# A graph network on one core: a sixth looked-up tile in its second layer, split terms written in their own order, a block of columns moved to ScalarE

## Chip, cores and metric

One core of a Trainium2 chip runs the whole kernel. The metric is the device time of one execution in microseconds; three runs were taken before the change. The profile is of a further execution.

## The reference

Four graph layers one after another on 3125 nodes with 16 channels and 100000 edges, sorted by destination. Each one normalises the node rows, cuts them at zero, computes a message for every edge from the rows of its two ends, and sums the messages by node:

```python
h = jnp.maximum(_layernorm(x, axis=-1), 0.0)
x = x + _L0_gnn_ref(h, edge_index, ...)        # two-sided reflections of both ends
h = jnp.maximum(_layernorm(x, axis=-1), 0.0)
x = x + _L1_gnn_ref(h, src, dst, edge_weight)  # w * xi * xj / (5 + 0.9 xi + 0.1 xj), summed by src
h = jnp.maximum(_layernorm(x, axis=-1), 0.0)
x = x + _L2_gnn_ref(h, edge_index, 0, ...)     # h[row] * norm, summed by col
h = jnp.maximum(_layernorm(x, axis=-1), 0.0)
x = x + _L3_gnn_ref(h, edge_attr_16, ...)      # a matrix for each edge, times h[src], summed by dst
```

## The kernel before

The layers are numbered `n` = 0 to 3 in the code; the text calls them first to fourth. The edges lie in 800 tiles of 128. A chunk is 16 tiles (`CT`), a layer has 50 chunks, and `s`, the chunk's parity, chooses between two buffers of most things. Each engine has its own program, and semaphores tie them; loops run over pairs of chunks (`PAIRS`), so the order of the work is written out by hand, engine by engine.

**Where the rows of the edges' sources come from.** For 16 - `PT[n]` tiles of a chunk POOL gathers them from a table in memory, one indirect DMA for each tile (L658), after a copy of the indices (L648). The last `PT[n]` tiles are looked up on TensorE. `SyncE` (SP) loads the low and high digit of every source node, spread over 112 partitions (L524, L533, L541). `columns` (L1463, in it L1470) compares the low digits with each of `B` = 4 blocks of row numbers on VectorE (DVE). `pick` (L2103) multiplies these columns with the split table (`q` = 0 for its high part, 1 for its low part). The looked-up tiles go in units of up to four (`UNITS`). `keep_high` (L1475) zeroes on DVE what has another high digit, and `fold_unit` (L2119) sums the partitions that are left, a matmul for each tile and `q`. ScalarE (ACT) copies the folded rows to where the gathers put theirs (L939, L968).

In the second layer (`PT` = 5) a unit of four and a unit of one are looked up; the unit of one uses a quarter of the bank `p_folded[s]`. In the third (`PT` = 12) there are three units of four.

**Sums by source (first and second layer).** A message is split into two or three parts of 16 bits: in the first layer by ACT (`parts0`, L769, the first part) and DVE (`split_message`, L1595, the rest), in the second by DVE (`split3`, L1141: part 0, remainder, part 1, part 2). Each part lies as channel by tile, since `weigh` (L1137) and the matmuls want it so, while the message lies as tile by channel:

```python
parts = [part_b[:, q].rearrange("p c t -> p t c") for q in range(3)]
c.link(v.tensor_copy(parts[0], msg), lambda: meanwhile(5))
```

So these instructions run through a tile's channels first: they read in a row and write 16-bit elements 32 bytes apart. `weigh` spreads a part over seven groups of nodes, DVE and ACT make onehots of the low digit (L1119, L788 to L810), and TensorE multiplies both (`scatter_group`, L1919).

**Second layer, one chunk.** DVE (`chunk1`, L1687): the next chunk's columns, the message, `split3` with onehots, weighing and `keep_high` of unit 1 between its steps, then `keep_high` of unit 0, the last weighing, `s_stat`. TensorE (`layer1`, L2133): wait for `s_stat`, half of the scatter, the picks of the chunk after the next, the other half, the folds.

**First layer.** ACT (`ahead0`, L894, and `parts0`): squares, `parts0`, then `pack` (L880: copies out of the gather buffer, which free it, and out of `wide`), on which TensorE's transposes wait (`mlp0`, L1971). After every 10 chunks DVE scans a block of sums by destination (`scan_block`, L1550).

**Third layer.** No messages: the rows go straight to `wide`. DVE (`chunk2`, L1739) alternates `keep_high` of three units with the next chunk's four columns; ACT copies the gathered rows (L964), which frees the gather buffer, and the folded ones (L968). Scans as above.

Of the kernel before, what the change touches and what calls it, by code (L numbers as in the profile page):

```python
# [5 lines left out]
ALU = mybir.AluOpType  # L6
# [8 lines left out]
C = 16  # L15
E = 100000
EP = 128
# [27 lines left out]
PT = {0: 3, 1: 5, 2: 12, 3: 4}  # L45
# [42 lines left out]
def gnn_program(nc, x, src, dst, edge_attr, edge_weight, w1_0t, b1_0, w2_0t, b2_0,  # L88
# [17 lines left out]
    with ExitStack() as ctx:  # L106
# [210 lines left out]
        s_ohs = sem("s_ohs")  # L317
        s_turned = sem("s_turned")
# [72 lines left out]
        def unit_masked(n, u, s):  # L391

            o, tiles = UNITS[n][u]
            if n == 1:
                return part_of(prod16, s * 8 * EP if u == 0 else (2 * 8 + s * 2) * EP, (2, tiles * EP))
            return part_of(prod16, u * 8 * EP, (2, tiles * EP))
# [4 lines left out]
        def unit_picked(n, u, s):  # L401
            if n == 1 and u == 1:
                return p_folded[s][0:NP, 2 * EP:4 * EP].rearrange("p (q w) -> p q w", q=2)
            return picked[n][u if n == 2 else s][0:NP, :, 0:UNITS[n][u][1] * EP]

# [21 lines left out]
        def _(sp):  # L427
# [62 lines left out]
            def sorted_order():  # L490
# [250 lines left out]
        def _(act):  # L741
# [27 lines left out]
            def parts0(i2, ends_of):  # L769
# [3 lines left out]
                for d in ends_of:  # L773
                    last = nc.scalar.activation(part_h[:, 0, d].rearrange("p c t -> p t c"), m[:, :, d, :], ACT.Copy)
# [96 lines left out]
            def sorted_order():  # L871
# [86 lines left out]

                act.sem_inc(s_gfree[2], 2)
                act.sem_inc(s_put_in[2], 2)  # L960
                with act.Fori(0, PAIRS) as i:
                    for s in range(2):
                        act.wait_ge(s_gat[2][s], (i + 1) * ((CT - PT[2]) * 16))
                        nc.scalar.activation(wide[:, bass.ds(i * (2 * CT) + s * CT, CT - PT[2]), :],  # L964
                                             gat[:, s, 0:CT - PT[2], 0:C], ACT.Copy).then_inc(s_gfree[2], 1)

                        act.wait_ge(s_folded[2], (2 * i + s + 1) * UN[2] + RING[2])
                        nc.scalar.activation(wide[:, bass.ds(i * (2 * CT) + (s * CT + CT - PT[2]), PT[2]), :],  # L968
                                             p_folded[s][0:EP, 0:PT[2] * C].rearrange("p (t c) -> p t c", c=C),
                                             ACT.Copy, scale=1.0 / SCALE16).then_inc(s_put_in[2], 1)  # L970
# [21 lines left out]
        def _(dve):  # L992
# [424 lines left out]
            def sorted_order():  # L1417
# [45 lines left out]
                def columns(n, i, s, chunk, blocks):  # L1463
# [8 lines left out]
                    if blocks[-1] == B - 1:  # L1472
                        last.then_inc(s_oht[n], 1)

                def keep_high(n, s, chunk, u):  # L1475
# [5 lines left out]
                    v.scalar_tensor_tensor(unit_masked(n, u, s),  # L1481
                                           digits_of(n, s)[:, 1, o * EP:(o + tiles) * EP].unsqueeze(1)
                                           .to_broadcast((NP, 2, tiles * EP)),
                                           row_high[:, 0:1], unit_picked(n, u, s), ALU.is_equal, ALU.mult
                                           ).then_inc(s_masked[n], 1)
# [924 lines left out]
```

## Time and profile before

| | |
|---|---|
| median of 3 runs | 3448.83 us (3445.82 to 3449.4) |
| the profiled execution, its own time | 3448.05 us |
| its span in the profile | 3446.2 us |
| busy: TensorE matmuls, VectorE, ScalarE, GpSimd | 2705.8, 2779.3, 1208.5, 2284.3 us |
| the costliest group: POOL's gathers L658, 1800 times | 1873.1 us |

A row of the profile gives a busy time and the idle time ahead of it with what ended it ("<-"). TensorE's matmuls are pipelined, so a row's time reaches a little into the next one's; on DVE and ACT a row's last tenth lies beside the next row's start. The share of the whole span says little here, since the four layers have different limits; each is read by its own stretch: about 266 to 1230 us, 1230 to 2090, 2110 to 2510 and 2620 to 3400.

### The profile page before, as it was taken

How to read it: one execution, taken by the hardware profiler on the slowest of the kernel's cores; microseconds unless marked ns; L12 is line 12 of the kernel's file. 1: busy time of each engine (PE TensorE's matmuls, PEld its weight loads, DVE VectorE, ACT ScalarE, POOL GpSimd, SP SyncE). 2: the span in 40 equal slices, each digit the busy share in tenths (PEclk: the TensorE clock that was granted, in tenths of full speed). 3: DMA queues.
4: the chain of work that ended last, by engine and by line, in shares of the span. 5: the costliest groups of instructions: out<-in, count | busy, mean ns of one | idle time of the engine just before them, and what ended most of it. 6: DMA issues, size and time to landing. Idle time of an engine off the chain costs nothing. (4 is left out here: it accounts for less than half of the span.)

```text
span 3446.2 us, 55150 instructions
## 1 busy us (share of the span) xinstructions
PE 2705.8 (79%) x15942; PEld 2134.5 (62%) x15942; DVE 2779.3 (81%) x5714; ACT 1208.5 (35%) x2268; POOL 2284.3 (66%) x2358
## 2 busy tenths in 40 slices
PE   5519989898999804999999996888847888879892
PEld 5507777676777604888888884444415666656661
DVE  8757989888797829999999996888825898888883
ACT  0005656565564403666666662000001211212220
POOL 0277777777676267777777773655534777777774
PEclk8557999999998957999999998999956999999896
DMA  3031111111111022222111112333301221211211
GB/s 115 9 109 17 19 32 18 31 18 33 15 18 30 18 53 75 25 24 26 25 24 26 24 21 57 110 111 109 95 18 35 38 49 36 55 46 41 49 36 24
DMA packets 154215, 147.75 MB, mean 43 GB/s; under 512 B 62464, under 2 KB 136198, under 8 KB 150973
## 3 DMA queue, kind: packets, MB, share of 16 engines
q1 hardware_dynamic: 85628, 123.39, 12.4%
q0 software_dynamic: 68544, 23.89, 6.7%
q8 instruction: 16, 0.26, 0.0%
q14 instruction: 27, 0.21, 0.0%
HBM read 117.10 MB, written 30.02 MB: 43 GB/s over the span
## 5 line engine op out<-in xcount | busy, mean ns | idle before, releaser
L658 POOL DMA_INDIRECT gat<-table,istage x1800 | 1873.1, 1041 | 585.4 <-issue 493.7
L1919 PE MATMUL p_ends<-onehot,stat_m 128*112 128x448 bf16 x4000 | 975.2, 398 | 43.7 <-DVEq L1719 32.9
L1919 PEld LDWEIGHTS p_ends<-onehot,stat_m 128*112 128x112 bf16 (+1 forms) x4000 | 889.9, 305 | 109.4 <-issue 82.8
L1119 DVE TENSOR_SCALAR onehot<-iota_lo,lstage 128x448 bf16<-128x448 f16 x1000 | 360.3, 373 | 95.3 <-PE p_ends L1919 95.2
L658 POOL DMA_INDIRECT gat<-table2f,istage x200 | 208.3, 1042 | 149.1 <-ACT wide L964 95.0
L853 ACT ACTIVATE hid<-p_pair,b1c 128x512 f32<-128x512 f32 x200 | 126.5, 684 | 497.1 <-PE p_pair L2249 497.1
L2115 PE MATMUL p_pair<-stat_m,tabs 112*112 112x512 f16 x800 | 196.7, 390 | 62.8 <-DVE stat_m L1470 62.8
L1999 PEld LDWEIGHTS p_pair<-w,hid 128*128 128x128 f32 x1600 | 209.8, 205 | 50.5 <-issue 48.8
L788 ACT ACTIVATE ea<-iota_lo,lstage 128x448 f16<-128x448 f16 x200 | 122.1, 658 | 331.9 <-PE p_ends L1919 266.1
L1470 DVE TENSOR_SCALAR stat_m<-onehot,row_lo 112x1536 f16<-112x1536 f16 (+1 forms) x400 | 185.9, 516 | 44.3 <-DVE wide L1827 25.7
L1999 PE MATMUL p_pair<-w,hid 128*128 128x32 f32 x1600 | 216.3, 287 | 0.0
L2271 PE MATMUL p_pair<-w2t,hid 128*128 128x256 f32 x800 | 208.6, 406 | 5.3 <-DVEq L1816 5.0
L2271 PEld LDWEIGHTS p_pair<-w2t,hid 128*128 128x128 f32 x800 | 154.7, 201 | 38.4 <-DVEq L1816 14.8
L2012 PE MATMUL p_ends<-stat_m,tabs 112*119 112x384 f16 x400 | 85.3, 363 | 117.9 <-DVE stat_m L1470 117.4
L707 POOL DMA_INDIRECT starts<-rows,first_edge x56 | 58.6, 1046 | 174.5 <-DVEq L1441 142.9
L2115 PEld LDWEIGHTS p_pair<-stat_m,tabs 112*112 112x112 f16 x800 | 98.4, 133 | 121.2 <-issue 70.9
L1481 DVE SCALAR_TENSOR_TENSOR prod<-onehot,row_high,p_pair 112x1024 f16<-112x1024 f16 x100 | 127.7, 1277 | 54.7 <-PE p_pair L2115 48.8
L1137 DVE TENSOR_TENSOR stat_m<-part_b,hmask_s 128x1792 bf16<-128x1792 bf16 x150 | 162.8, 1086 | 1.7
L717 POOL DMA_INDIRECT last_rows<-running,last_edge x84 | 79.6, 947 | 125.7 <-DMA running<-wide 101.1
L2317 PE MATMUL p_ends<-stat_m,tabs 112*112 112x512 f16 x400 | 105.2, 409 | 54.2 <-DVE stat_m L1470 54.2
L758 ACT ACTIVATE hid<-p_pair,b1c 128x512 f32<-128x512 f32 x150 | 97.2, 682 | 127.4 <-PE p_pair L1987 127.4
L2012 PEld LDWEIGHTS p_ends<-stat_m,tabs 112*119 112x119 f16 x400 | 58.0, 150 | 132.0 <-issue 92.6
(330 smaller groups left out, 5361.5 us busy)
## 6 DMA issues: line engine op xcount, KB each, us to landing
onehot<-digits_t SPq DMA_DIRECT2D x100, 336.0 KB, 4.0
gat<-table,istage POOLq DMA_INDIRECT x1800, 2.4
running<-wide SPq DMA_DIRECT2D x15, 1280.0 KB, 4.7
stat_m<-starts SPq DMA_DIRECT2D x10, 1600.0 KB, 6.4
onehot<-digits_t SPq DMA_DIRECT2D x50, 224.0 KB
stat_m<-digits_t SPq DMA_DIRECT2D x50, 178.5 KB
starts<-wide SPq DMA_DIRECT2D x1, 8000.0 KB, 23.5
packed<-digits_t SPq DMA_DIRECT2D x25, 280.0 KB, 4.3
```

The source lines that it names most:

```text
L658: pool.indirect_dma_start(row(s, t, d), None, table, bass.IndirectOffsetOnAxis(istage[:, s, d, t:t + 1], 0)).then_inc(landed[s], 16)
L788: last = nc.scalar.activation(far[j][:, q, :], iota_lo[:, :], ACT.Abs, bias=lstage[:, s, 0, t:t + 1], scale=-1.0)
L853: nc.scalar.activation(hid[:, j, :], p_hid[j % 2][:, 0:4 * EP], ACT.Relu, bias=b1c_3[:, 0:1]).then_inc(s_hs[3], 1)
L1119: row = v.tensor_scalar(onehot_row(4, g, 0, k), iota_lo[0:EP, :], lstage[:, s, 0, t:t + 1], None, ALU.is_equal)
L1137: return v.tensor_tensor(out2.rearrange("p (h c) t -> p h c t", h=H), part.unsqueeze(1).to_broadcast((EP, H, C, CT)), mask.unsqueeze(2).to ...
L1470: last = v.tensor_scalar(oht[n][:, s, b, :], digits_of(n, s)[0:NP, 0, :], row_lo[:, b:b + 1], None, ALU.is_equal)
L1481: v.scalar_tensor_tensor(unit_masked(n, u, s), digits_of(n, s)[:, 1, o * EP:(o + tiles) * EP].unsqueeze(1) .to_broadcast((NP, 2, tiles * EP)),
L1919: last = te.matmul(acc, masks[:, s, q, :, g * og + k], onehot_row(ring, g, d, k), start=False, stop=False, skip_group_check=True)
L1999: last = te.matmul(p_ab[s][0:EP, t * 2 * C:(t + 1) * 2 * C], hid[:, j, q * EP:(q + 1) * EP], w2_0[:, :], start=False, stop=True, skip_grou ...
L2012: last = te.matmul(p_picked0, tabs_r[:, k % B, k // B, :], oht[0][:, s, k % B, :], start=k == 0, stop=k == 2 * B - 1)
L2115: last = te.matmul(unit_picked(n, u, s)[:, q, :], tabs[:, b, q, :], oht[n][:, s, b, o * EP:(o + tiles) * EP], start=b == 0, stop=b == B - 1)
L2271: last = te.matmul(p_w[j % banks][0:EP, u * OO:(u + 1) * OO], hid[:, j // 2, at:at + EP], w2t_3[:, :, :].rearrange("k o i -> k (o i)"), st ...
```

## The change

- `PT[1]` goes from 5 to 6: the second layer gathers ten tiles and looks up six. Its unit 1 now has two tiles. For it both table parts are summed in the same bank (`summed`): one accumulation over `q` and `b`, one `keep_high` that writes 32-bit values, and a fold of one 32-bit matmul for each tile with `fold_z`.
- `split3`, `split_message` and `parts0` run through a channel's tiles first: they write their 16-bit parts in a row and read the message (and `split3` its 32-bit remainder, which it also writes so) with steps of 128 bytes.
- In the third layer the last of the four blocks of columns is made by ACT (`column2`) as relu(1 - |digit - row|), in two instructions through `away`. It stands ahead of the previous chunk's copies in ACT's queue. `pick` of unit 0 waits for it too (`s_column`). The low digits are loaded again after the pick of unit 0 that read the columns (`s_picked[2]`), no longer after DVE's columns alone.

```diff
-PT = {0: 3, 1: 5, 2: 12, 3: 4}
+PT = {0: 3, 1: 6, 2: 12, 3: 4}
...
         def unit_masked(n, u, s):
             o, tiles = UNITS[n][u]
+            if n == 1 and u == 1:
+                return prod[:, :, :, :].rearrange("p t a c -> p (t a c)")[0:NP, (8 + 2 * s) * EP:(8 + 2 * s + tiles) * EP]
...
         def unit_picked(n, u, s):
             if n == 1 and u == 1:
-                return p_folded[s][0:NP, 2 * EP:4 * EP].rearrange("p (q w) -> p q w", q=2)
+                return p_folded[s][0:NP, 2 * EP:(2 + UNITS[1][1][1]) * EP]
...
+        def summed(n, u):
+            return n == 1 and u == 1
...
-                        sp.wait_ge(s_oht[2], 2 * i + s - 1)
+                        sp.wait_ge(s_picked[2], (2 * i + s) * UN[2] + 1)
...
-                    last = nc.scalar.activation(part_h[:, 0, d].rearrange("p c t -> p t c"), m[:, :, d, :], ACT.Copy)
+                    last = nc.scalar.activation(part_h[:, 0, d], m[:, :, d, :].rearrange("p t c -> p c t"), ACT.Copy)
...
+                away = packed16[0:NP, 0:PT[2] * EP]
+                def column2(i, s, chunk):
+                    act.wait_ge(s_lob[2][s], (i + 1) * 16)
+                    act.wait_ge(s_picked[2], (chunk + 1) * UN[2])
+                    act.wait_ge(s_column, chunk + 1)
+                    nc.scalar.activation(away, digits_of(2, s)[0:NP, 0, :], ACT.Abs, bias=row_lo[:, B - 1:B],
+                                         scale=-1.0).then_inc(s_away, 1)
+                    act.wait_ge(s_away, chunk + 1)
+                    nc.scalar.activation(oht[2][:, s, B - 1, :], away, ACT.Relu, bias=ones[0:NP, 0:1],
+                                         scale=-1.0).then_inc(s_column, 1)
...
+                column2(0, 0, 0)
+                with act.Fori(0, PAIRS - 1) as i:
+                    column2(i, 1, 2 * i + 1)
+                    rows2_of(i, 0)
+                    column2(i + 1, 0, 2 * i + 2)
+                    rows2_of(i, 1)
...
-                parts = [part_b[:, q].rearrange("p c t -> p t c") for q in range(3)]
-                c.link(v.tensor_copy(parts[0], msg), lambda: meanwhile(5))
-                c.link(v.tensor_tensor(mt[:, :, 0, :], msg, parts[0], ALU.subtract), lambda: meanwhile(6))
-                c.link(v.tensor_copy(parts[1], mt[:, :, 0, :]), lambda: meanwhile(7))
-                c.link(v.tensor_tensor(parts[2], mt[:, :, 0, :], parts[1], ALU.subtract), lambda: meanwhile(8))
+                parts = [part_b[:, q] for q in range(3)]
+                across = msg.rearrange("p t c -> p c t")
+                rest = mt[:, :, 0, :].rearrange("p c t -> p c t")
+                c.link(v.tensor_copy(parts[0], across), lambda: meanwhile(5))
+                c.link(v.tensor_tensor(rest, across, parts[0], ALU.subtract), lambda: meanwhile(6))
+                c.link(v.tensor_copy(parts[1], rest), lambda: meanwhile(7))
+                c.link(v.tensor_tensor(parts[2], rest, parts[1], ALU.subtract), lambda: meanwhile(8))
...
-                    v.tensor_tensor(part_h[:, 1, 0].rearrange("p c t -> p t c"), m[:, :, 0, :],
-                                    part_h[:, 0, 0].rearrange("p c t -> p t c"), ALU.subtract).then_inc(s_split0, 1)
+                    v.tensor_tensor(part_h[:, 1, 0], m[:, :, 0, :].rearrange("p t c -> p c t"), part_h[:, 0, 0],
+                                    ALU.subtract).then_inc(s_split0, 1)
...
-                        columns(2, i_next, 1 - s, chunk + 1, (2, 3))
+                        columns(2, i_next, 1 - s, chunk + 1, (2,))
...
+                if n == 2 and u == 0:
+                    pe.wait_ge(s_column, chunk + 2)
...
+                        if summed(n, u):
+                            to, begin, end = unit_picked(n, u, s), q == 0 and b == 0, q == 1 and b == B - 1
...
+                    if summed(n, u):
+                        last = te.matmul(to, masked[:, k * EP:(k + 1) * EP], fold_z[:, 0:C], start=True, stop=True)
```

`rows2_of` holds the two copies of the old loop (L964, L968) unchanged. Three places show what the engines now have in their queues.

TensorE in the second layer's loop, odd chunk: `hid` and `tabs` are the columns and the split table of a pick, `fold` and `prod` those of a fold. Before:

```order
L2115 MATMUL p_xt<-hid,tabs 112x128 [waits s_masked1]
L2115 MATMUL p_xt<-hid,tabs 112x128 x7
L2115 MATMUL p_pair<-hid,tabs 112x512 [waits s_masked1,s_put_in1,s_oht1]
L2115 MATMUL p_pair<-hid,tabs 112x512 x7
...
L2129 MATMUL p_xt<-fold,prod 128x16 [waits s_put_in1,s_masked1]
L2129 MATMUL p_xt<-fold,prod 128x16
L2129 MATMUL p_xt<-fold,prod 128x16 [waits s_put_in1,s_masked1]
L2129 MATMUL p_xt<-fold,prod 128x16 x7
```

and now:

```order
L2158 MATMUL p_xt<-hid,tabs 112x256 [waits s_masked1]
L2158 MATMUL p_xt<-hid,tabs 112x256 x7
L2158 MATMUL p_pair<-hid,tabs 112x512 [waits s_masked1,s_put_in1,s_oht1]
L2158 MATMUL p_pair<-hid,tabs 112x512 x7
...
L2173 MATMUL p_xt<-fold_z,prod 128x16 [waits s_put_in1,s_masked1]
L2173 MATMUL p_xt<-fold_z,prod 128x16
L2176 MATMUL p_xt<-fold,prod 128x16 [waits s_put_in1,s_masked1]
L2176 MATMUL p_xt<-fold,prod 128x16 x7
```

The picks of unit 1 are twice as wide, and its folds are two with `fold_z`; the number of matmuls and their places are as before.

ACT in the third layer's loop, the even half: `onehot` is the digits' buffer, `stat_m` the columns, `packed` the place of `away`. Before:

```order
L964 ISA [waits s_gat2_0]
L964 ACTIVATE wide<-gat 128x64
L967 ISA
L968 ISA [waits s_folded2]
L968 ACTIVATE wide<-p_e 128x192
```

and now:

```order
L974 ISA [waits s_lob2_1]
L976 ACTIVATE packed<-onehot,row_lo 112x1536 [waits s_column,s_picked2]
L979 ACTIVATE stat_m<-packed,ones 112x1536 [waits s_away]
L984 REGISTER_ALU
L985 ISA [waits s_gat2_0]
L985 ACTIVATE wide<-gat 128x64
L988 ISA
L989 ISA [waits s_folded2]
L989 ACTIVATE wide<-p_e 128x192
```

Two instructions of 1536 elements and their waits now stand ahead of the copy that frees the gather buffer.

## Rows read from the trace of the kernel before

**Rows 1.** Stretches in three layers: us; PE, PEld, DVE, ACT, POOL busy; clock; DMA.
```profile
400.00:800.00 400.00, 364.40 (x2043) 296.73 (x2043) 358.00 (x936) 235.11 (x440) 310.89 (x309) 0.97 0.16 24
1400.00:1700.00 300.00, 275.66 (x1488) 247.15 (x1488) 279.75 (x554) 190.60 (x338) 236.65 (x238) 0.95 0.21 25
2150.00:2450.00 300.00, 243.47 (x1891) 148.95 (x1890) 257.54 (x328) 20.64 (x78) 181.30 (x199) 0.96 0.36 107
```
**Rows 2.** Timeline, first layer, ACT and PE: start, us, instruction, idle before and releaser.
```profile
620.84 1.31 ACT L774 ACTIVATE part_h<-m 128x256 f16<-128x256 f32 x1
...
622.84 0.33 PE L1975 MATMUL p_xt<-identity,packed 128*128 128x128 f32 x1 [1.01 <-ACT packed L885]
```
**Rows 3.** Lines L883 and L884 of ACT: ns min/median/max, first and last start.
```profile
L883 ACT ACTIVATE packed<-gat x50: 407/696/728, 250.8 to 1153.7; 128x256 f32<-128x256 f32 x50
...
L884 ACT ACTIVATE rs<-gat x50: 208/223/255, 251.1 to 1154.3; 128x16 f32<-128x16 f32 x50
```
**Rows 4.** Timeline of POOL, first layer: first gathers of chunks 3 and 49.
```profile
268.54 0.94 POOL L658 DMA_INDIRECT gat<-table,istage  x1 [0.30 <-issue]
...
1122.83 0.94 POOL L658 DMA_INDIRECT gat<-table,istage  x1 [0.30 <-issue]
```
**Rows 5.** Waits of POOL between those two: us in total, times, longest.
```profile
POOL gat L658 <- ACT rs L884: 32.1, 20, 11.5
```
**Rows 6.** Timeline of DVE, first layer: one of the scans.
```profile
838.14 7.19 DVE L1554 TENSOR_TENSOR_SCAN wide<-same,tail,wide  x16
```
**Rows 7.** Timeline of DVE, second layer: the four instructions of split3 and a weighing.
```profile
1971.67 0.71 DVE L1144 CAST part_b<-m 128x256 bf16<-128x256 f32 x1
...
1972.42 0.63 DVE L1145 TENSOR_TENSOR mt<-m,part_b 128x256 f32<-128x256 f32 x1
...
1974.21 0.74 DVE L1146 CAST part_b<-mt 128x256 bf16<-128x256 f32 x1
...
1975.36 1.27 DVE L1147 TENSOR_TENSOR part_b<-mt,part_b 128x256 bf16<-128x256 f32 x1
...
1976.64 1.08 DVE L1137 TENSOR_TENSOR stat_m<-part_b,hmask_s 128x1792 bf16<-128x1792 bf16 x1
```
**Rows 8.** Line L1258 of DVE, the first step of every chunk's message.
```profile
L1258 DVE TENSOR_SCALAR mt<-gat x50: 273/284/293, 1327.6 to 2071.2; 128x256 f32<-128x256 f32 x50
```
**Rows 9.** Timeline of PE, second layer; the last row is from the fourth.
```profile
1964.77 5.38 PE L1919 MATMUL p_ends<-onehot,stat_m 128*112 128x448 bf16 x24 [0.32 <-DVEq L1719]
1969.98 0.61 PE L2115 MATMUL p_xt<-hid,tabs 112*112 112x128 f16 x8
...
1977.25 0.39 PE L1925 MATMUL p_ends<-zeros 1*112 1x448 bf16 x1
1978.98 0.45 PE L2129 MATMUL p_xt<-fold,prod 112*128 112x16 f16 x10 [1.33 <-DVE prod L1481]
1980.24 6.85 PE L1919 MATMUL p_ends<-onehot,stat_m 128*112 128x448 bf16 x24 [0.81 <-DVEq L1719]
...
3257.77 1.08 PE L2325 MATMUL p_xt<-fold_z,prod 112*128 112x32 f32 x8
```
**Rows 10.** Timeline of DVE and PE, third layer, one chunk.
```profile
2317.35 1.28 DVE L1481 SCALAR_TENSOR_TENSOR prod<-onehot,row_high,p_pair 112x1024 f16<-112x1024 f16 x1 [1.00 <-PE p_pair L2115]
...
2320.80 1.14 DVE L1470 TENSOR_SCALAR stat_m<-onehot,row_lo 112x1536 f16<-112x1536 f16 x2
...
2322.07 1.93 PE L2115 MATMUL p_pair<-stat_m,tabs 112*112 112x512 f16 x8 [0.76 <-DVE stat_m L1470]
...
2324.13 1.28 DVE L1481 SCALAR_TENSOR_TENSOR prod<-onehot,row_high,p_pair 112x1024 f16<-112x1024 f16 x1 [1.00 <-PE p_pair L2115]
```
**Rows 11.** Line L1876 of DVE, a copy of weights that turns two axes.
```profile
L1876 DVE COPY w2t<-w2s x1: 353/353/353, 142.2 to 142.2; 128x256 f32<-128x256 f32 x1
```
**Rows 12.** Groups of ACT by shape: xcount, busy us, mean ns, idle before.
```profile
L788 ACT ACTIVATE pr<-iota_lo,lstage 128x448 f16<-128x448 f16 x200 | 121.1, 652 | 0.0
...
L964 ACT ACTIVATE wide<-gat 128x64 f32 x50 | 12.6, 252 | 19.4 <-DMA gat<-table2f,istage 17.2
```

More of the change, by code:

```diff
@@ L317, in gnn_program @@
         s_ohs = sem("s_ohs")
+        s_away = sem("s_away")
+        s_column = sem("s_column")
         s_turned = sem("s_turned")
@@ L393, in unit_masked @@
             o, tiles = UNITS[n][u]
+            if n == 1 and u == 1:
+                return prod[:, :, :, :].rearrange("p t a c -> p (t a c)")[0:NP, (8 + 2 * s) * EP:(8 + 2 * s + tiles) * EP]
             if n == 1:
-                return part_of(prod16, s * 8 * EP if u == 0 else (2 * 8 + s * 2) * EP, (2, tiles * EP))
+                return part_of(prod16, s * 8 * EP, (2, tiles * EP))
             return part_of(prod16, u * 8 * EP, (2, tiles * EP))
@@ L959, in sorted_order @@
                 act.sem_inc(s_gfree[2], 2)
                 act.sem_inc(s_put_in[2], 2)
[L961 to L970, printed above, removed]
+                act.sem_inc(s_column, 1)
@@ L971, in sorted_order @@
+                column2(0, 0, 0)
[4 more added lines that the diff above has]
+                    rows2_of(i, 1)
+                column2(PAIRS - 1, 1, CHUNKS - 1)
+                for s in range(2):
+                    rows2_of(PAIRS - 1, s)
                 hidden2(sorted_step)
@@ L1471, in columns @@
                                                ALU.is_equal)
-                    if blocks[-1] == B - 1:
+                    if blocks[-1] == (B - 2 if n == 2 else B - 1):
                         last.then_inc(s_oht[n], 1)
@@ L1480, in keep_high @@
                     dve.wait_ge(s_folded[n], chunk * UN[n] + units_done(n, u))
[L1481 to L1485, printed above, removed]
+                    high = digits_of(n, s)[:, 1, o * EP:(o + tiles) * EP]
+                    if not summed(n, u):
+                        high = high.unsqueeze(1).to_broadcast((NP, 2, tiles * EP))
+                    v.scalar_tensor_tensor(unit_masked(n, u, s), high, row_high[:, 0:1], unit_picked(n, u, s),
+                                           ALU.is_equal, ALU.mult).then_inc(s_masked[n], 1)
                 def split_rows0():
@@ L1758, in scan2 @@
                     scan_block(Chain(dve, s_chain[2], o * 2).link, o)
-                columns(2, 0, 0, 0, range(B))
+                columns(2, 0, 0, 0, range(B - 1))
                 with dve.Fori(0, LAG) as i:
@@ L2114, in pick @@
                     for b in range(B):
-                        last = te.matmul(unit_picked(n, u, s)[:, q, :], tabs[:, b, q, :],
-                                         oht[n][:, s, b, o * EP:(o + tiles) * EP], start=b == 0, stop=b == B - 1)
+                        if summed(n, u):
+                            to, begin, end = unit_picked(n, u, s), q == 0 and b == 0, q == 1 and b == B - 1
+                        else:
+                            to, begin, end = unit_picked(n, u, s)[:, q, :], b == 0, b == B - 1
+                        last = te.matmul(to, tabs[:, b, q, :], oht[n][:, s, b, o * EP:(o + tiles) * EP],
+                                         start=begin, stop=end)
                 last.then_inc(s_picked[n], 1)
@@ L2127, in fold_unit @@
                 for k in range(tiles):
-                    for q in range(2):
-                        last = te.matmul(p_folded[s][0:EP, (o + k) * C:(o + k + 1) * C],
-                                         masked[:, q, k * EP:(k + 1) * EP], fold[:, :], start=q == 0, stop=q == 1)
+                    to = p_folded[s][0:EP, (o + k) * C:(o + k + 1) * C]
+                    if summed(n, u):
+                        last = te.matmul(to, masked[:, k * EP:(k + 1) * EP], fold_z[:, 0:C], start=True, stop=True)
+                    else:
+                        for q in range(2):
+                            last = te.matmul(to, masked[:, q, k * EP:(k + 1) * EP], fold[:, :],
+                                             start=q == 0, stop=q == 1)
                 last.then_inc(s_folded[n], 1)
```

8 lines of the change are left out of this document (added).

## The prediction

> **What bounds the kernel now.** I read the busy time by stretches first, then each layer's timeline, then single lines and groups for prices. A chunk is 16 edge tiles; every layer here has 50. The change touches three layers, and each has another limit [rows 1]: in the second VectorE (DVE) is busy 279.75 of 300 us, in the first DVE and TensorE (PE) some nine tenths, in the third nothing is full.
>
> *First layer.* PE goes round without a gap but one: before each chunk's transposes it waits 1.01 us for ScalarE's (ACT) last `packed` copy [rows 2]. Ahead of that copy ACT does `parts0` (L774), 1.31 us for 256 elements. It delays more than itself: the copy right behind it (L883) takes 0.70 in the median and 0.41 at the least [rows 3]. GpSimd (POOL) is as near the edge. From chunk 3 to chunk 49 its first gathers are 854.3 us apart, and before any gather it idles 0.30 at the least [rows 4]. In that stretch it waited 32.1 us for ACT to free a buffer, 20 times [rows 5], so 26.1 more than those 0.30, and (854.3 - 26.1) / 46 = 18.0 us a chunk is its own pace: 13 gathers and a copy. ACT's copies that free the buffer average (1154.3 - 251.1) / 49 = 18.4 [rows 3]. The waiting follows the scans, in each of which DVE does nothing else for 7.19 us [rows 6].
>
> *Second layer.* Its 50 chunks start (2071.2 - 1327.6) / 49 = 15.18 us apart [rows 8]. DVE runs one instruction behind the other. PE needs less: 5.21 us for the first half of the scatter, 7.28 for two picks and the second half, 0.3 to the folds, 0.45 for them, 13.3 in all; it stands idle 1.33 before the folds and 0.81 behind them [rows 9]. For about a tenth of the time its clock is at the 1.2 GHz level (granted mean 0.95 [rows 1]); a first half that meets this takes 6.85 instead of 5.38 [rows 9]. POOL is full there too: 236.65 busy and 238 times about 0.30 make up the 300 us [rows 1, 4].
>
> *Third layer.* A closed ring: `keep_high` of unit 0, two columns, `keep_high` of unit 1, two columns, then the next chunk's pick, which PE cannot begin before the columns are there (0.76 us idle, released by DVE), then `keep_high` again (1.00 idle, released by PE). From 2317.35 to 2324.13 that is 6.78 us [rows 10].
>
> **The change, part by part.**
>
> *Terms in their own order.* The four DVE instructions of `split3` take 0.71, 0.63, 0.74 and 1.27 us, 3.35 together [rows 7]. The three slow ones write two-byte elements 32 bytes apart; the one of 0.63 only reads them so. After the change those three write in a row and read four-byte elements 128 bytes apart. The nearest row reads 256 four-byte elements 64 bytes apart and writes them in a row, in 353 ns [rows 11]. The lower bound is the same count read in a row, 284 ns [rows 8]; the upper is no gain. I take 0.35 for the two casts, and 0.6 for the last, which has two sources, as the 0.63 has. That second one now reads and writes its remainder with steps. The scans do both with steps of 64 bytes, 16 of 160 elements in 7.19 us [rows 6], 2.8 ns an element, so 256 cost at most 0.75; I leave it at 0.63. A onehot follows each of the others, so I count from start to start: a cast with its onehot goes from 0.75 to 0.52, twice, and the last from 1.28 (1975.36 to 1976.64) to 0.78. That takes 0.95 us a chunk off DVE's path, between 0.1 and 1.3.
>
> In the first layer the same turn takes some 0.6 off DVE's `split_message`, which is beside PE's work and is worth nothing there, and makes ACT's `parts0` a read with steps and a write in a row. ACT reads 16 elements 160 bytes apart in 0.223 us [rows 3], so steps cost it little: 0.4 to 0.7 instead of 1.31, and with the copy behind it 0.6 to 0.8 less ahead of PE's transposes. PE's gap all but closes. What is late next is POOL, which does not change: at 18.0 its last chunk begins at 268.54 + 46 x 18.0 = 1096.5, 26 us earlier. Then the last copy, now 31.5 us behind that gather (1154.3 - 1122.83), may come up to 10 sooner, as ACT no longer lags. The stalls after the scans will still block POOL now and then. I take 26 of the 36; bounds 8 and 36.
>
> *Sixth tile in the second layer.* POOL issues 10 gathers a chunk instead of 11, 1.3 us less, so it leaves the bound (13.9). On DVE four columns grow from 640 to 768 elements. In the third layer two of 1536 take 1.14 [rows 10], so 4 x 128 more cost at most 0.19; I take 0.13. `keep_high` of unit 1 still covers 256 elements (two tiles once, not one tile twice): nothing. On PE the eight picks of unit 1 are 128 columns wider: 1024 columns at the scatter's rate (24 x 448 in 5.21 us) cost 0.5. Its fold becomes two four-byte products for two two-byte ones; four such take 1.08 us in the fourth layer [rows 9], so +0.45. PE: 13.3 + 0.95 = 14.25. The load of the digits grows by a fifth, starts when the masks are done and has most of a chunk; ACT's copy of the looked-up rows grows by 16 elements: both stay hidden as long as a chunk lasts 14 us.
>
> DVE: 15.18 - 0.95 + 0.13 = 14.36; PE 14.25; POOL 13.9. Three engines within half a microsecond: I take 14.4, so 49 x 0.78 = 38 us. Bounds: 5 if DVE gains only the 0.1 or PE's low clock stays, 54 if PE alone bounds it at 14.1.
>
> *A column on ACT in the third layer.* DVE builds three of four; the ring loses half of 1.14, I count 0.53. ACT makes the fourth in two instructions of 1536, ahead of the two copies by which POOL's buffer and the looked-up bank come free. From 64 elements in 252 ns to 448 in 652 [rows 12], 1.05 ns an element, one takes 1.8, both with their waits 3.8. ACT's own ring is then pick 1.95, fold 0.2, copy 0.3, column 3.8: 6.25, level with DVE's 6.78 - 0.53. The Trainium skill ("VectorE: DVE Perf Modes", section "The TRN2 errata — SBUF-src ops pay a fixed extra latency per instruction") gives ScalarE 224 cycles and one per element from SBUF; by that estimate one takes 1.47 and ACT's ring is 5.6, clear of DVE's. The copies now stand about 4 us later in ACT's queue; two gather buffers give POOL two rings, 12.5, for that and four gathers of 1.3. On the queue of SP the low digits' load waits for a pick instead of the columns, but it stands behind the high digits' load anyway. 49 x 0.53 = 26, less 2 for the first chunk, which waits for ACT: 24. Bounds: 5 more time (ACT late) and 30 less.
>
> **The sum.** 26 + 38 + 24 = 88 off the profiled execution's 3448.05, which lies 0.8 under the median of the runs: 3361 for the median. About 0.2% (7 us) is what a measurement of this kernel can tell from no change.
>
> **Rivals.**
>
> *Steps cost alike, read or written (slower).* The price may lie in the step itself, on whichever side. Then the casts stay at 0.7 and the last at 1.27, the remainder, now stepped on both sides, rises by 0.64, the columns add 0.13: 0.77 x 49 = 38 more in the second layer, nothing in the first, 24 less in the third: 3463. It decides against the change in that layer once the four instructions come to more than 3.22. The Trainium skill ("SBUF — State Buffer", section "Door 1: The DMA port swizzle (why `[64,N]` ≈ `[32,N]`)") says that every access that goes to a new 16-byte line pays a penalty, which the new reads all do. Against it speak the 353 ns of the stepped copy, and the 0.63, which reads with steps at half the price of the write [rows 7, 11]. 7%.
>
> *PE takes the second layer over.* If its share of low clock stays with 0.95 us more work in every chunk, it loses half of a tenth of the time, 0.75 a chunk, and needs 15.0: the layer gains 8 and the time is 3391. For it: PE has only 0.1 to spare. Against: the low clock comes where PE stands idle 1.33 and 0.81, and that shrinks. 13%.
>
> *POOL's waits stay in the first layer.* If the stall behind each scan still blocks the buffer as long, some 5 are won there: 3382. 12%.
>
> *ACT becomes the third layer's bound.* If its time goes with the elements, from the 652 ns alone, one instruction is 2.24, its ring 7.1, and the layer gains nothing: 3385 to 3392. 11%.
>
> **How the numbers follow.** The forecast has 57%, its own range 3328 (36 + 54 + 30 off) to 3380. The three rivals that lose only a part lie at 3382 to 3392, one with half of another beside it at 3405; beyond that is the slower one, and below 3328 hardly anything. So 3328 to 3405. Faster by over 0.2% (below 3442) 0.91, within it 0.02, slower 0.07.
>
> **What would show it.** In the profile after: the casts near 0.35 and the last of `split3` near 0.6; chunk to chunk 14.4 in the second layer with PE's granted clock near 1; `parts0` under 0.7, POOL's first gathers 18.0 apart, and ACT waiting for them; the third layer's ring at 6.25 with ACT's two instructions under 1.9 each. The forecast is wrong if the four instructions stay above 3.2, or if the second or third layer keeps its pace.

## The result, and the profile of the changed kernel

The changed kernel takes 3357.74 us (median of 4 runs, 3341.10 to 3368.14) beside 3448.45 for the kernel before on the same chip: ratio 0.9734, 95% interval 0.9683 to 0.9784. That is 91 us less; 3361 was forecast. The four runs lie in two pairs, 3341.10 and 3347.36, and 3368.11 (the profiled execution) and 3368.14, so that the median is a time near which no run lies; the experiments show why.

Its stretches, as in [rows 1] (us; TensorE, its weight loads, VectorE, ScalarE, GpSimd busy; granted clock; DMA):

```profile
400.00:800.00 400.00, 376.04 (x1996) 304.01 (x1995) 343.65 (x918) 217.95 (x429) 295.00 (x303) 0.91 0.16 23
1400.00:1700.00 300.00, 293.08 (x1602) 268.81 (x1601) 274.74 (x585) 199.16 (x353) 240.02 (x227) 0.99 0.18 30
2100.00:2400.00 300.00, 259.79 (x1988) 156.99 (x1987) 250.42 (x318) 149.12 (x166) 177.24 (x209) 0.95 0.40 118
```

In the second layer TensorE is now busy 293 of 300 us at almost the full clock, and VectorE's share fell; which engine sets this layer is read behind the experiments. In the first layer the clock is lower than before, 0.91 for 0.97.

**First layer.** ScalarE's `parts0` and the copies behind it by line (ns min/median/max), TensorE's wait before its transposes and, beside the scan at 467.65, before a pick, and GpSimd's wait for ScalarE between 269 and 1109 us, the stretch that [rows 5] covers:

```profile
L783 ACT ACTIVATE part_h<-m x50: 640/674/697, 283.6 to 1166.0; 128x256 f16<-128x256 f32 x50
L892 ACT ACTIVATE packed<-gat x50: 407/420/440, 251.9 to 1138.0; 128x256 f32<-128x256 f32 x50
```
```profile
453.00 0.66 PE L2012 MATMUL p_xt<-identity,packed 128*128 128x128 f32 x4 [0.48 <-ACT packed L894]
...
477.60 2.81 PE L2049 MATMUL p_ends<-stat_m,tabs 112*119 112x384 f16 x8 [7.21 <-DVE stat_m L1507]
```
```profile
POOL gat L667 <- ACT rs L893: 36.1, 7, 11.2
```

`parts0` halved (1.31 to 0.67), the copy went from 0.70 to 0.42, and TensorE's gap from 1.01 to 0.48. GpSimd's waits did not shrink; they come in 7 pieces instead of 20, up to 11.2 us each.

**Second layer.** The first step of every message, as in [rows 8], and `split3` as in [rows 7]:

```profile
L1295 DVE TENSOR_SCALAR mt<-gat x50: 278/285/368, 1311.2 to 2020.0; 128x256 f32<-128x256 f32 x50
```
```profile
1561.69 0.28 DVE L1183 CAST part_b<-mt 128x256 bf16<-128x256 f32 x1
...
1562.53 0.41 DVE L1184 TENSOR_TENSOR part_b<-mt,part_b 128x256 bf16<-128x256 f32 x1
...
1573.79 0.37 DVE L1181 CAST part_b<-m 128x256 bf16<-128x256 f32 x1
...
1574.55 0.60 DVE L1182 TENSOR_TENSOR mt<-m,part_b 128x256 f32<-128x256 f32 x1
```

The layer starts 16.4 us earlier than before, and its chunks are (2020.0 - 1311.2) / 49 = 14.47 us apart for 15.18: 34.8 less. `split3` costs 1.66 instead of 3.35. In the chunk shown TensorE goes through folds, scatter and picks without a gap; in the whole stretch from 1400 to 1700 us it waits 12 times for VectorE, 6.7 us in all:

```profile
1566.25 0.62 PE L2173 MATMUL p_e<-fold_z,prod 112*128 112x16 f32 x4
1566.72 0.34 PE L2176 MATMUL p_e<-fold,prod 112*128 112x16 f16 x8
1566.92 5.36 PE L1956 MATMUL p_ends<-onehot,stat_m 128*112 128x448 bf16 x24
1572.12 1.04 PE L2158 MATMUL p_xt<-hid,tabs 112*112 112x256 f16 x8
1572.99 1.89 PE L2158 MATMUL p_pair<-hid,tabs 112*112 112x512 f16 x8
```

**Third layer.** One ring, as in [rows 10], and ScalarE's two instructions by line:

```profile
2245.86 1.28 DVE L1521 SCALAR_TENSOR_TENSOR prod<-onehot,row_high,p_pair 112x1024 f16<-112x1024 f16 x1 [1.75 <-PE p_pair L2158]
...
2247.91 1.57 ACT L979 ACTIVATE stat_m<-packed,ones 112x1536 f16<-112x1536 f16 x1
...
2249.31 0.61 DVE L1507 TENSOR_SCALAR stat_m<-onehot,row_lo 112x1536 f16<-112x1536 f16 x1
...
2250.14 1.93 PE L2158 MATMUL p_pair<-stat_m,tabs 112*112 112x512 f16 x8 [0.32 <-DVE stat_m L1507]
...
2252.20 1.28 DVE L1521 SCALAR_TENSOR_TENSOR prod<-onehot,row_high,p_pair 112x1024 f16<-112x1024 f16 x1 [1.09 <-PE p_pair L2158]
```
```profile
L976 ACT ACTIVATE packed<-onehot,row_lo x50: 1574/1576/1577, 2060.3 to 2410.3; 112x1536 f16<-112x1536 f16 x50
L979 ACT ACTIVATE stat_m<-packed,ones x50: 1574/1575/1579, 2061.9 to 2411.9; 112x1536 f16<-112x1536 f16 x50
```

The ring takes 6.34 us for 6.78. ScalarE's column is ready at 2249.48, VectorE's last at 2249.92, and TensorE's wait is put down to VectorE: ScalarE is not the bound. From the layer's first to its last `keep_high` of unit 0 it is 348.6 us (2067.5 to 2416.1) for 375.2.

16.4 + 34.8 + 26.6 = 77.8 of the 80.1 us by which the profiled span is shorter (3446.2 to 3366.1).

### The profile page after: what moved, and what is told of

It is laid out like the page before. It is cut to its first block, busy times and chain, and to the rows that moved or that the text cites. A ratio compares the mean times of both kernels' runs of the same rounds, so it can differ in the third digit from the quotient of the medians.

```text
span 3366.1 us, 55513 instructions
## 1 busy us (share of the span) xinstructions
PE 2714.0 (81%) x16042; PEld 2155.4 (64%) x16042; DVE 2681.0 (80%) x5664; ACT 1334.2 (40%) x2368; POOL 2224.7 (66%) x2308
## 4 chain that ended last, share of the span: by engine, by line
PE 32%; DVE 22%; POOL 17%; issue 17%; DMA 6%; ACT 3%; DVEq 1%; POOLq 0%; ACTq 0%; SPq 0%
POOL gat L667 13%; PE p_ends L1956 12%; PE p_pair L2036 6%; DMA gat<-table,istage 4%; PE p_pair L2158 3%; DVE prod L1521 3%; PE p_ends L2049 2%; DVE wide L1591 2%; POOL last_rows L726 2%; DVE wide L1580 2%; DVE stat_m L1171 2%; DVE stat_m L1507 2%; PE p_pair L2024 2%; POOL starts L716 2%; PE p_e L2024 2%
## 5 line engine op out<-in xcount | busy, mean ns | idle before, releaser
L667 POOL DMA_INDIRECT gat<-table,istage x1750 | 1831.4, 1046 | 584.6 <-issue 465.5
L1956 PE MATMUL p_ends<-onehot,stat_m 128*112 128x448 bf16 x4000 | 952.1, 391 | 19.3 <-DVE onehot L1153 9.1
L1956 PEld LDWEIGHTS p_ends<-onehot,stat_m 128*112 128x112 bf16 (+1 forms) x4000 | 875.4, 305 | 73.5 <-issue 56.7
L1153 DVE TENSOR_SCALAR onehot<-iota_lo,lstage 128x448 bf16<-128x448 f16 x1000 | 338.5, 351 | 94.8 <-PE p_ends L1956 94.8
L667 POOL DMA_INDIRECT gat<-table2f,istage x200 | 199.3, 996 | 151.1 <-ACT wide L985 98.0
L1507 DVE TENSOR_SCALAR stat_m<-onehot,row_lo 112x512 f16<-112x512 f16 (+1 forms) x350 | 154.4, 488 | 41.6 <-DVE wide L1864 23.4
L1171 DVE TENSOR_TENSOR stat_m<-part_b,hmask_s 128x1792 bf16<-128x1792 bf16 x150 | 162.5, 1084 | 1.7
```

The lines of the kernel that those rows point to most:

```text
L667: pool.indirect_dma_start(row(s, t, d), None, table, bass.IndirectOffsetOnAxis(istage[:, s, d, t:t + 1], 0)).then_inc(landed[s], 16)
L1153: row = v.tensor_scalar(onehot_row(4, g, 0, k), iota_lo[0:EP, :], lstage[:, s, 0, t:t + 1], None, ALU.is_equal)
L1171: return v.tensor_tensor(out2.rearrange("p (h c) t -> p h c t", h=H), part.unsqueeze(1).to_broadcast((EP, H, C, CT)), mask.unsqueeze(2).to ...
L1507: last = v.tensor_scalar(oht[n][:, s, b, :], digits_of(n, s)[0:NP, 0, :], row_lo[:, b:b + 1], None, ALU.is_equal)
L1956: last = te.matmul(acc, masks[:, s, q, :, g * og + k], onehot_row(ring, g, d, k), start=False, stop=False, skip_group_check=True)
```

## The experiments

### Each part alone

Each of these four is the kernel before with one part of the change: `a1_split_terms` with the edit of `split3` alone, `a2_sixth_tile` with `PT[1]` = 6 and the summed unit, `a3_column` with the third layer's column, `a4_first` with `parts0` and `split_message`.

> The kernel before with split3's new order alone; five tiles are looked up in the second layer as before. Theory A: VectorE sets that layer's pace and GpSimd, with 11 gathers and a copy, only stretches beside it; the four instructions lose 1.7 of their 3.35 us, so a chunk falls from 15.18 to about 14.1 and the kernel gains 45 to 60 (about 3395). Theory B: GpSimd is full in its own right; 11 gathers and a copy need about 15.1 whatever VectorE does, the layer gains 10 at most (3438 to 3448), VectorE waits for gathers in nearly every chunk, and the turned order pays only together with the sixth tile.

> The kernel before with the sixth looked-up tile alone (summed unit, ten gathers); split3 as before. Theory A (VectorE sets the pace): four columns of 768 elements for 640 add 0.1 to 0.2 us a chunk, 5 to 10 more in all (3454 to 3459). Theory B (GpSimd is full in its own right): a gather less frees it by 1.3, but VectorE needs its 15.0 to 15.2 still, so between 10 less and 5 more (3438 to 3454). If VectorE's own need is well under 15.18, 20 or more less.

> The kernel before with the third layer's column on ScalarE alone. The profile of the changed kernel shows 26.6 less from the first to the last keep_high of unit 0 in that layer; if the parts do not touch each other, the kernel loses 26 (about 3422) and its other layers keep their times. If the gain hung on the other edits, it is under 15.

> The kernel before with the first layer's two instructions turned alone (ScalarE's parts0, VectorE's split_message). Theory A: the layer gives 16 in an execution whose TensorE clock stays low for some 34 us behind two or more scans, and 30 or more where it does not, so the runs of this kernel spread over 10 us or more (3415 to 3435) while those of the kernel before stay within 4. Theory B: the spread of the changed kernel comes from another layer; then the runs of this one lie within 4 us of each other.

Measured, beside 3450.9 for the kernel before:

```
a1_split_terms   3454.19   ratio 1.0014 [1.0000, 1.0028]
a2_sixth_tile    3461.83   ratio 1.0029 [1.0017, 1.0042]
a3_column        3422.24   ratio 0.9913 [0.9897, 0.9930]
a4_first         3435.22   ratio 0.9957 [0.9940, 0.9973]
```

The two edits of the second layer gain nothing alone; together they gave 34.8 in the profile of the changed kernel. Its chunk starts by line, and who waits between 1400 and 1700 us (us in total, times, longest), for `a1_split_terms` and then for `a2_sixth_tile`:

```profile
L1261 DVE TENSOR_SCALAR mt<-gat x50: 281/294/351, 1329.5 to 2076.8; 128x256 f32<-128x256 f32 x50
```
```profile
DVE mt L1261 <- DMA gat<-table,istage: 23.4, 19, 1.9
```
```profile
L1265 DVE TENSOR_SCALAR mt<-gat x50: 276/282/295, 1330.4 to 2086.1; 128x256 f32<-128x256 f32 x50
```
```profile
POOL gat L665 <- DVEq L1270: 24.2, 19, 1.6
```

With five tiles a faster VectorE waits 1.2 us in 19 of the stretch's 20 chunks for a gather: theory B of the first, whose time came 6 us above its range. With six tiles and the old `split3` GpSimd waits as much for VectorE, and the chunk is longer, (2086.1 - 1330.4) / 49 = 15.42 us for 15.18; its four columns take some 0.41 to 0.44 each for 0.38. That is theory A of the second, again 3 us above its range. Two engines were full at once. `a3_column` lost 28.7: that part stands by itself.

`a4_first` gave 15.7, but the spread that theory A claimed was not there: its runs span 6.7 us, those of the kernel before 16.7.

### Which part of the first layer, and the clock behind its scans

`b1_first_act` is the kernel before with `parts0` alone. `c0_changed_again` is the changed kernel once more. `c1_busy_scans` adds 34 products of zeros to TensorE's open sums in one chunk behind each of four scans (`scanned`; the loop over pairs is cut into blocks for that, and no run has the cut loop without the products):

```diff
+                def keep_busy():
+                    for _ in range(34):
+                        te.matmul(acc, zeros[:, 0:NP], zeros[:, :], start=False, stop=False, skip_group_check=True)
...
                     def between(k):
+                        if k == 0 and scanned:
+                            keep_busy()
                         if k == 0 and not last:
                             pick0(s, chunk + 2)
```

> The kernel before with ScalarE's parts0 turned alone; VectorE's split_message as before. Theory A: parts0 carries the first layer's gain and split_message hangs beside TensorE's work, so this kernel equals the one with both turned (3435, that is 12 to 18 under the kernel before). Theory B: VectorE's 0.5 us a chunk counts as well, and this kernel is at 3442 or above.

> The changed kernel itself, to stand beside the next three on the same chip: 3340 to 3370.

> The changed kernel; TensorE adds 34 products of zeros to the first layer's sums while it waits for each of the four scans between blocks (the loop over pairs is cut into blocks for that). Theory A: the stall behind a scan is TensorE's low clock, which follows its idle 7.2 us; kept busy it stays at the full clock, the second chunk after a scan falls from 24 to 26 us to 16 to 19, GpSimd waits less behind the scans, and the kernel is 20 to 30 under the changed one (3315 to 3340) with runs closer together. Theory B: GpSimd, freed late by the scan itself, holds the layer: the chunk intervals behind the scans shorten but the layer ends within 8 us of where it did.

```
b1_first_act       3418.26   (3412.01 to 3420.48)   ratio 0.9897 [0.9880, 0.9913]
c0_changed_again   3348.03   (3343.41 to 3369.59)   ratio 0.9718 [0.9685, 0.9751]
c1_busy_scans      3331.19   (3331.04 to 3332.21)   ratio 0.9650 [0.9633, 0.9666]
```

`b1_first_act` fell outside both theories: less of the change is 17 us faster than more of it (3418.26 beside the 3435.22 of `a4_first`). The stretches around the first scan, in the changed kernel's first profile, in `c0_changed_again` and, behind the row of its added products, in `c1_busy_scans` (the clock is the third number from the end):

```profile
476.00:486.00 10.00, 8.40 (x24) 4.84 (x26) 9.80 (x25) 1.27 (x2) 7.57 (x8) 0.50 0.44 143
486.00:500.00 14.00, 14.00 (x48) 10.72 (x46) 4.54 (x15) 6.16 (x11) 7.59 (x9) 0.50 0.14 16
500.00:514.00 14.00, 14.00 (x62) 11.07 (x63) 11.87 (x33) 5.27 (x11) 6.63 (x7) 0.73 0.10 12
```
```profile
476.00:486.00 10.00, 6.80 (x20) 3.88 (x21) 8.80 (x24) 1.26 (x2) 7.70 (x9) 0.50 0.39 139
486.00:500.00 14.00, 13.53 (x75) 11.12 (x74) 9.71 (x32) 8.32 (x17) 10.09 (x11) 0.91 0.16 20
```
```profile
475.11 6.59 PE L2067 MATMUL p_ends<-zeros 128*112 128x448 bf16 x34
```
```profile
476.00:486.00 10.00, 9.24 (x50) 5.97 (x48) 8.80 (x23) 0.94 (x2) 7.86 (x9) 1.00 0.40 140
486.00:500.00 14.00, 13.51 (x81) 11.76 (x81) 13.84 (x42) 9.23 (x19) 10.94 (x12) 1.00 0.17 21
```

After a scan, over which TensorE stands idle 7.21 us, its clock is at 1.2 GHz (0.50), in one execution for far longer than in another of the same kernel; VectorE (4.54 of 14 us busy) and GpSimd (7.59) then stand and wait. With TensorE kept busy the clock stays at 2.4 GHz (1.00). The second interval between VectorE's chunk starts (lines L1226 and L1263) behind each of the four scans, in us:

```
before             18.8   19.4   26.3   26.3
a4_first           26.3   26.3   24.2   18.9
b1_first_act       19.5   19.0   19.2   19.4
changed, profile   26.3   26.3   24.3   18.9
c0_changed_again   19.4   18.7   18.6   18.7
c1_busy_scans      15.4   15.4   15.4   15.4
```

So the layer's length in an execution depends on how long the clock stays down behind each of the four scans. The sums for `a4_first` and `b1_first_act` differ by 18.6, about their 17. `c1_busy_scans` ends the layer at 1277.9, 10.8 before `c0_changed_again` and 33.3 before the changed kernel's first profile; its runs lie within 1.2 us. It is also the fastest kernel of the study that computes everything. Theory A holds in its mechanism. Its sizes were off: the kernel gains 17 beside `c0_changed_again` for 20 to 30, and the second chunk falls to 15.4, below the 16 to 19 expected.

### The first layer with the clock out of the way

`d1_busy_old_split` is `c1_busy_scans` with `split_message` as before the change; `d2_before_busy` is the kernel before with the same added products; `e1_old_split_twelve` is `d1_busy_old_split` without the first layer's 13th gather (`CT - PT[0] - 1` in the gathers and in ScalarE's wait; that tile's rows are ones, set once).

> The changed kernel with TensorE kept busy over the first layer's scans (3331), and split_message as before the change. Theory A: split_message hangs beside TensorE's and GpSimd's work, and what set the kernel with both instructions turned 17 behind the one with parts0 alone was only how often the clock stayed low behind a scan; then this one lies within 4 of 3331. Theory B: the turned split_message itself costs the first layer time; then 3315 to 3322. Theory C: it is worth its 0.5 us a chunk: 3345 or more.

> The kernel before with TensorE kept busy over the first layer's scans and nothing else. The clock is then out of the comparison, and the time of the first layer beside the changed kernel's with the same addition is what parts0 gives by itself. Theory A: 26 to 36 of it (the first layer of this kernel ends 5 to 20 sooner than in the kernel before, 3430 to 3445, since GpSimd's waits behind the scans remain). Theory B: the kernel before loses as much to the clock as the changed one did, and falls by 25 or more (under 3425); then parts0 gives 20 or less.

> The changed kernel with TensorE kept busy over the first layer's scans and split_message as before (3349), and GpSimd leaves out the last of the first layer's 13 gathers in each chunk (that tile's rows are ones, set once). Theory A: the old split_message cost its 18 through GpSimd, whose gathers lie longer beside VectorE's 16-bit instructions when VectorE's order shifts (mean 1.062 us for 1.034), so that 18.05 a chunk is GpSimd's pace there; with 12 gathers it falls out of the bound, and the kernel reaches 3325 to 3335, no less, since VectorE's chunks and scans need about 17.4. Theory B: it cost VectorE's own path 0.6 us in every chunk; then GpSimd does not matter and it stays at 3343 or above.

```
d2_before_busy        3424.91 (3419.27 to 3433.40)   first layer's end 1304.1   second layer 742.9
d1_busy_old_split     3349.13 (3342.58 to 3354.63)                     1293.2                704.2
c1_busy_scans         3331.19 (3331.04 to 3332.21)                     1277.9                703.3
e1_old_split_twelve   3337.36 (3336.84 to 3341.01)                     1272.6                712.6
```

(The first layer's end is the second's first message, its length from there to the last one.) With the clock held, `parts0` gives 1304.1 - 1293.2 = 10.9 and `split_message` another 15.3: theory C of `d1_busy_old_split` in size, and theory B of `d2_before_busy`, which is 26.8 under the kernel before for "25 or more". The two shares are differences between single executions, and the runs of `d2_before_busy` span 14 us and those of `d1_busy_old_split` 12, so each is known to some microseconds only. The half microsecond a chunk was not won on VectorE's own path, as `e1_old_split_twelve` shows below. GpSimd between 330 and 1080 us in `d1_busy_old_split` and in `c1_busy_scans` (busy us, mean ns of one):

```profile
L667 POOL DMA_INDIRECT gat<-table,istage x541 | 574.4, 1062 | 158.9 <-issue 142.4 <-DMA gat<-table,istage 9.8 <-POOL istage L657 6.7
L657 POOL COPY istage<-ends 128x32 int32 x42 | 16.8, 399 | 0.1
```
```profile
L667 POOL DMA_INDIRECT gat<-table,istage x558 | 577.1, 1034 | 163.9 <-issue 154.7 <-DMA gat<-table,istage 6.7 <-POOL istage L657 2.6
L657 POOL COPY istage<-ends 128x32 int32 x43 | 11.0, 255 | 0.1
```

The code on GpSimd is the same. A gather takes 0.028 us less, which is 0.36 for the 13 of a chunk, and the copy of the indices 0.14 less; together that is the 0.5 by which a chunk comes sooner. In the next piece of `d1_busy_old_split` three gathers take over 1.5 us, where 0.94 is the least:

```profile
455.62 1.58 POOL L667 DMA_INDIRECT gat<-table,istage  x1 [0.30 <-issue]
457.50 1.54 POOL L667 DMA_INDIRECT gat<-table,istage  x1 [0.30 <-issue]
459.34 1.71 POOL L667 DMA_INDIRECT gat<-table,istage  x1 [0.30 <-issue]
461.36 0.95 POOL L667 DMA_INDIRECT gat<-table,istage  x1 [0.30 <-issue]
```
```profile
455.62 1.26 DVE L1635 TENSOR_TENSOR part_h<-m,part_h 128x256 f16<-128x256 f32 x1
...
457.20 1.03 DVE L1171 TENSOR_TENSOR stat_m<-part_h,hmask_s 128x1792 f16<-128x1792 f16 x1
...
458.24 0.61 DVE L1547 SCALAR_TENSOR_TENSOR part_b<-stat_m,high_r,p_ends 119x384 f32<-119x384 f16 x1
...
459.15 1.08 DVE L1171 TENSOR_TENSOR stat_m<-part_h,hmask_s 128x1792 f16<-128x1792 f16 x1
```

The first began with the old `split_message` (L1635), the second while a weighing (L1171) ran, the third while the other did, and each ended after it, the last two 0.8 us after. Counted over the same 750 us, the gathers that share over 0.25 us with a weighing have a mean of 1.45 (88 of them) in `d1_busy_old_split` and 1.33 (97) in `c1_busy_scans`; those that share as much with `split_message` and none with a weighing, 1.03 (58) and 0.94 (38). About half of the 0.028 lies in the first kind and a third in the second, an estimate from these means. The Trainium skill ("SBUF — State Buffer", section "SBUF: two separate sides") says that VectorE and GpSimd share one pair of ports, which some of VectorE's instructions hold as long as they run; these rows agree, but no run here took the weighing away.

`e1_old_split_twelve` is the test of GpSimd: without one gather the first layer ends 20.6 sooner with the same old `split_message`, and 5.3 sooner than in `c1_busy_scans`. So GpSimd set the pace there, and not VectorE's own path: theory A holds for that layer. No run has twelve gathers with the turned `split_message`; whether the old one costs something beside the gathers is not shown. The kernel came 2 us above the range, as the second layer, whose code was not touched, took 8.4 longer there than in `d1_busy_old_split`.

### What sets the second layer now

`c2_seventh` is the changed kernel with `PT[1]` = 7 (the unit of two becomes one of three; one buffer of digits moves to an unused plane of `stat_h`). `d3_busy_nine` is `c1_busy_scans` without the second layer's tenth gather.

> The changed kernel with a seventh looked-up tile in the second layer (nine gathers). Theory A: TensorE (293 of 300 us busy) now sets that layer's pace; 1024 more columns in the picks and one more fold of 32-bit values cost 0.65 a chunk, 14.47 becomes about 14.9, and the kernel is 15 to 30 slower than the changed one. Theory B: GpSimd with ten gathers still sets it; a gather less lets the chunk fall to VectorE's 13.9 to 14.1 and the kernel is 15 to 25 faster. In between, if both have nearly the same need.

> The changed kernel with TensorE kept busy over the first layer's scans (3331), and GpSimd leaves out the last of the second layer's ten gathers in each chunk: one tile's rows are not fetched, all else is done. Theory A: GpSimd with ten gathers sets that layer's 14.35; with nine the chunk falls to what TensorE needs, 14.0 to 14.1, and the kernel gains 12 to 18. Theory B: TensorE already sets it; under 5. If VectorE were far below both, more than 18 is still shut out by TensorE's 293 of 300 busy.

`c2_seventh` took 3355.42, 7 above `c0_changed_again` beside it; `d3_busy_nine` 3319.05, 12.1 under `c1_busy_scans`. The stretch from 1400 to 1700 us and GpSimd's wait in it for the first, and for the second the stretch, GpSimd's wait and TensorE's:

```profile
1400.00:1700.00 300.00, 300.00 (x1629) 272.45 (x1628) 277.54 (x579) 197.26 (x349) 221.69 (x207) 1.00 0.19 32
```
```profile
POOL gat L670 <- DVEq L1303: 31.9, 21, 1.6
```
```profile
1400.00:1700.00 300.00, 295.17 (x1635) 271.96 (x1636) 278.00 (x591) 203.89 (x361) 224.68 (x213) 1.00 0.17 30
```
```profile
POOL gat L667 <- DVEq L1300: 26.8, 21, 1.6
```
```profile
PE p_ends L1956 <- DVEq L1756: 4.8, 11, 0.4
```

With seven tiles TensorE is busy without a pause, and its 14.56 a chunk ((2007.2 - 1293.8) / 49) sets the layer: between the two theories of `c2_seventh`. With six tiles and nine gathers the chunk is (1969.8 - 1275.2) / 49 = 14.18; with ten it is 14.35 in `c1_busy_scans`. So the tenth gather held the changed kernel's second layer, by 0.17 a chunk. That is 8.7 us in the layer, between the two theories of `d3_busy_nine`; of the kernel's 12.1 another 2.7 were won ahead of the layer, where the code is the same. With nine gathers GpSimd waits for VectorE in every chunk of the stretch and TensorE in half of them, while VectorE waits for no other engine (20.6 us for its own results beside 278.0 busy). VectorE stood 0.17 behind GpSimd, and TensorE behind VectorE.

## The prediction against the runs

**The total** came out 3 us from the forecast, in part by luck, as the first layer shows. **The third layer** came out as forecast. The ring was put at 6.25 and is 6.34; the layer gave 26.6 in the profile, and `a3_column` alone 28.7, for 24. ScalarE's instruction takes 1.58, nearer to the estimate of 1.47 from the Trainium skill ("VectorE: DVE Perf Modes", section "The TRN2 errata — SBUF-src ops pay a fixed extra latency per instruction") than to the 1.8 taken from the rows; the rival of 2.24 is out. The rival by which steps cost alike is out too: the casts fell from 0.71 and 0.74 to 0.37 and 0.28. The Trainium skill ("SBUF — State Buffer", section "Door 1: The DMA port swizzle (why `[64,N]` ≈ `[32,N]`)") has a penalty for every access to a new line; the cast of 0.28 shows none, as the same count read in a row takes 0.28 [rows 8], and in the one of 0.37 it is at most 0.09.

**The second layer** was put at 14.4 and is 14.47 in the profile, 14.35 in `c1_busy_scans`; it gave 34.8 us, and 38.5 in `c0_changed_again`, for 38. The price of `split3` was too cautious, 1.66 for some 1.9. VectorE's 14.36 was near (14.18 with a gather less). TensorE's 14.25 was too high: 295.17 of 300 us busy at 14.18 a chunk is 13.95, an estimate. The step that failed is GpSimd's: "a gather less, 1.3 us less, so it leaves the bound (13.9)". It kept the bound, since its gathers grew beside a denser VectorE, from a mean of 1.065 to 1.135 us, ten times 0.07 (GpSimd between 1400 and 1700 us, before and after):

```profile
L658 POOL DMA_INDIRECT gat<-table,istage x218 | 232.2, 1065 | 63.6 <-issue 60.5 <-DVEq L1263 3.0
```
```profile
L667 POOL DMA_INDIRECT gat<-table,istage x207 | 235.0, 1135 | 60.2 <-issue 51.7 <-DMA gat<-table,istage 4.3 <-POOL istage L657 2.6
```

That VectorE and GpSimd were both full before was said; that each edit alone would give nothing follows from it and was not said. The rival by which low clock costs TensorE 0.75 a chunk is out (0.99 granted).

**The first layer** was put at 26. It gave 16.4 in the changed kernel's first profile and 38.9 in `c0_changed_again` (1327.6 to 1288.7): 26 lies between two outcomes that the prediction did not tell apart. So it is in part luck that the median, taken over runs at both ends, lies 3 us from 3361.

The working for `parts0` held where that part stands alone. In `b1_first_act` GpSimd's wait for ScalarE falls from 32.1 us to 2.1, its copies of the indices (L648) start 18.05 apart over 46 chunks (263.86 to 1094.01) for the 18.0 forecast, and the layer ends 32.3 sooner (1327.6 to 1295.3), between the 26 taken and the bound of 36.

Two steps failed. The first is that `split_message` is "worth nothing there" and that GpSimd "does not change" from its 18.0. With the old `split_message` that is its pace (18.03 in `d2_before_busy`, 18.02 in `d1_busy_old_split`); with the turned one it is 17.55 in `c1_busy_scans` (first gathers of chunks 3 and 49 at 269.22 and 1076.70), and the layer ends 15.3 sooner. The second is that the waits behind the scans were put down to VectorE's 7.19 us alone; the larger part is the chunk after, at TensorE's low clock. With the clock held and nothing else changed GpSimd's wait falls from 32.1 to 10.2 (`d2_before_busy`), and in the changed kernel from 36.1 to 4.2 (`c1_busy_scans`).

With the clock held the two edits also come to 26.2 (1304.1 to 1277.9). That is an agreement of the sum, not of its working: GpSimd is at 18.03 a chunk without `parts0` there, whose 10.9 lie behind GpSimd's last chunk (the last copy of the indices starts at 1093.61 without it and 1093.12 with it). In the first profile the rival in which GpSimd's waits stay had come true in its condition (36.1 us); the layer gave 16.4 and not that rival's 5.

What stays open: why the clock stays down longer behind one scan than behind another, and whether turning `split_message` makes that likelier (all four runs of `a4_first` lie above all four of `b1_first_act`). And why the second layer's length moves by up to 9 us (703.3 to 712.6) between kernels in which it has the same code; how gathers fall beside the weighings may be the cause (VectorE waited 13.0 us for gathers in the longest and 4.1 in the shortest), but that was only argued.

## What to carry over

Before costing an edit, ask for each engine of the loop what it would need alone; where two are full, an edit that frees one shows nothing until the other is freed as well, and the parts must be priced together. A pace read from an engine's busy rows is no constant: a gather's time depended on its neighbour's instructions. Where TensorE stands idle in a stretch, look at the granted clock of the stretch that follows, and compare two executions before taking either for the kernel; here 34 products of zeros behind each scan were worth 17 us to the changed kernel and 27 to the kernel before.

## What was not expected of the hardware

- 256 sixteen-bit elements written 32 bytes apart cost 0.71 to 1.27 us on VectorE and 1.31 on ScalarE; written in a row from four-byte elements 128 bytes apart they cost 0.28 to 0.60 and 0.67.
- A gather of GpSimd takes 0.94 us by itself and up to 1.9 beside VectorE's 16-bit weighing (1.92 at 1563.09 us in the changed kernel's first profile, the weighing beginning at 1563.11).
- Behind TensorE's idle 7.21 us its granted clock was 0.50; between 486 and 500 us it was back at 0.91 in one execution and still at 0.50 in another of the same kernel. 6.59 us of products with zeros kept it at 1.00.
